# Half of an output projection moved into the attention before it, and the work around the norms reordered

**Profile.** The page is one execution under the profiler, slowest core; times in us unless marked ns, Lnnn a source line. Parts: engine busy times, 40 slices in busy tenths (PEclk is TensorE's granted clock), DMA queues, the critical chain, the costliest instruction groups (busy, mean ns, idle before and its releaser), DMA issues.

```text
span 476.1 us, 8320 instructions
## 1 busy us (share of the span) xinstructions
PE 444.9 (93%) x2408; PEld 297.8 (63%) x2408; DVE 310.5 (65%) x1083; ACT 263.1 (55%) x673; POOL 198.5 (42%) x275
## 2 busy tenths in 40 slices
PE   3999998999999999999999999999899999999992
PEld 2766556766766666766666688744565566666661
DVE  6199677767767868899999625555564366223587
ACT  2544526676667676788878531077942276352122
POOL 2067447777786766711110001027601583132130
PEclk9999998999999999999999999999999999999999
DMA  8990270756845010010000049891110111110032
GB/s 276 216 286 3 46 209 15 108 81 83 116 76 81 23 45 3 1 45 2 2 0 1 3 149 389 296 380 55 58 33 13 33 44 46 57 34 12 23 110 89
DMA packets 35784, 42.15 MB, mean 89 GB/s; under 512 B 10176, under 2 KB 29760, under 8 KB 35232
## 3 DMA queue, kind: packets, MB, share of 16 engines
q1 hardware_dynamic: 34496, 38.58, 31.5%
q0 software_dynamic: 1104, 3.02, 1.8%
q10 hardware_dynamic: 144, 0.07, 0.1%
HBM read 27.22 MB, written 6.04 MB: 70 GB/s over the span
## 4 chain that ended last, share of the span: by engine, by line
PE 64%; DVE 14%; issue 6%; ACT 5%; DMA 4%; POOL 3%; SPq 2%; DVEq 0%; ACTq 0%
PE ps L1591 14%; PE ps L1605 8%; PE ps L1483 6%; PE ps L1266 5%; PE ps L226 4%; PE ps L233 4%; PE ps L1389 4%; PE ps L1338 3%; PE ps L225 3%; PE ps L1302 3%; SPq L401 2%; PE ps L1279 2%; DMA R<-R 2%; DVE EXP L255 2%; DVE R L246 2%
## 5 line engine op out<-in xcount | busy, mean ns | idle before, releaser
L269 POOL TENSOR_SCALAR MB<-MB,ri 128x128 f32<-128x128 f32 (+1 forms) x128 | 70.4, 562 | 34.1 <-DVE ri L261 33.6
L279 ACT ACTIVATE MB<-MB,mx 128x128 f32<-128x128 f32 (+1 forms) x128 | 57.1, 447 | 46.1 <-DVE mx L246 45.9
L246 DVE CUSTOM_DVE_ANT_0 MB<-ps,tables 128x128 f32<-128x128 f32 (+1 forms) x128 | 40.3, 353 | 25.4 <-PE ps L226 25.3
L1591 PE MATMUL ps<-EXP,rope_feat 128*128 x120 | 54.2, 594 | 0.2 <-issue 0.2
L279 ACT ACTIVATE R<-R,mx 128x128 f32<-128x128 f32 (+1 forms) x128 | 49.2, 446 | 9.3 <-DVE mx L246 9.1
L735 DVE TENSOR_TENSOR MB<-MB,ps 128x512 f32<-128x512 f32 x23 | 15.8, 685 | 56.6 <-ACT MB L1243 29.6
L1243 ACT ACTIVATE MB<-ps 128x512 f32<-128x512 f32 x23 | 13.7, 597 | 61.4 <-PE ps L1591 61.3
L255 DVE COPY EXP<-ps 128x384 f32<-128x384 f32 x80 | 43.7, 547 | 2.2 <-PE ps L233 2.2
L882 POOL TENSOR_TENSOR rstd<-ve,half_neg 128x2 f32<-128x2 f32 x12 | 9.2, 769 | 77.8 <-DVE ve L488 77.8
L246 DVE CUSTOM_DVE_ANT_0 R<-ps,tables 128x128 f32<-128x128 f32 (+1 forms) x128 | 39.3, 353 | 2.3 <-issue 1.2
L1591 PEld LDWEIGHTS ps<-EXP,rope_feat 128*128 128x128 f32 x120 | 22.5, 190 | 24.3 <-issue 23.9
(11 more groups left out here) (253 smaller groups left out, 1025.9 us busy)
## 6 DMA issues: line engine op xcount, KB each, us to landing
EXP<-in_w_gu SPq DMA_DIRECT2D x8, 1024.0 KB, 11.3
R<-R SPq DMA_DIRECT2D x64, 64.0 KB, 2.0
EXP<-in_w_dn SPq DMA_DIRECT2D x8, 512.0 KB, 11.8
EXP<-in_w_nope SPq DMA_DIRECT2D x1, 2048.0 KB, 10.5
EXP<-in_w_o SPq DMA_DIRECT2D x1, 2048.0 KB, 14.4
EXP<-xn SPq DMA_DIRECT2D x16, 128.0 KB, 4.6
EXP<-EXP SPq DMA_DIRECT2D x16, 128.0 KB, 4.8
MB<-sorted_rows SPq DMA_DIRECT2D x15, 128.5 KB, 2.0
```

The costliest lines, as they stand in the source:

```text
L246: last = nc.vector.tensor_tensor_reduce(out=c.scr[l % c.scr_depth][:, lo:hi], in0=ps[:, c.banks[l % c.depth], lo:hi], in1=mask[:, lo:hi], ...
L269: last = nc.gpsimd.tensor_scalar(v[:, lo:hi], v[:, lo:hi], ri[:, at, k + q:k + q + 1], 1.0, ALU.mult, ALU.mult)
L279: last = nc.scalar.activation(c.prob[l % c.prob_depth][:, lo:hi], c.scr[l % c.scr_depth][:, lo:hi], ACT.Exp, bias=c.least(l, q), scale=-1. ...
L1591: last = mm_(ps[:, bank, :], rows(k), weight(m, k * 2 * FF + w * FF, FF), start=(k == 0), stop=(k == 1))
```

**Starting point.**

- median of 3 runs: 476.73 us (476.57 to 477.3)
- profiled execution: 478.27 us, span of the core 476.1 us
- granted TensorE clock, mean: 0.994
- PE busy: 444.9 us (93%)
- DVE busy: 310.5 us (65%)
- ACT busy: 263.1 us (55%)
- POOL busy: 198.5 us (42%)
- chain that ended last: PE 64%, DVE 14%, issue 6%, ACT 5%, DMA 4%, POOL 3%

**Task.**

```python
x = L0_attn_hidden_states
xn = _layernorm(x, axis=-1)
s = _L0_attn_ref(xn, ...)          # 16 heads, latent attention, output x @ wo.T
g = _silu(_L0_ffn_ref(xn, ...))    # 16 heads of 16, second attention, keys and values shared
x = x + s * g
xn = _layernorm(x, axis=-1)
s = _L1_attn_ref(xn, ...)          # recurrent layer: W_z, W_h, softplus, cumulative log-sum-exp, norm
g = _silu(_L1_ffn_ref(xn, ...))    # router, one of 8 experts a token, one shared expert
x = x + s * g
```

**Patch.** The projection becomes `attended(k, m)`, one matmul (m of 16) of pair k. Pairs 0 and 1 are computed inside the second attention, one matmul at about every second unit; pair 2 in the attention's tail, between its last products; pair 3 partly before and partly between the transposes of the norm. Pair 0's result is copied to SBUF (`sres`) by ScalarE, since both use bank 7. The scores have three PSUM banks in place of four. The loop over the four iterations is unrolled on VectorE, ScalarE and TensorE (GpSimd keeps its loop), and the memsets that only the looped form had are gone. The Silu of the gate is done in four pieces. VectorE norms pair k-1 while pair k's statistics are on the way; router and recurrent inputs stand in another order and in other banks; ScalarE's softplus of the first half comes ahead of the router gate's exp. The load of the shared expert's weights comes after two experts' in place of five. In the last loop, the recurrent pairs' sum and statistics come at the head of a tile.

```diff
+        sres = R2[:, 6656:7168]
+        OUT_UNITS = ([u for u in range(6, 36) if u % 4 >= 2], [u for u in range(38, 64) if u % 4 >= 2 or u in (45, 53)])
+        OUT_BANKS = (7, 7, 6, 5)
+        KH = (4, 2, 7, 6, 5, 4, 1, 3)
...
-            bank = ps[:, c.banks[l % c.depth], :]
+            bank = ps[:, c.banks[u % c.depth], :]
...
-            if not isinstance(i, int):
-                nc.vector.memset(stand[:, l:l + 1], 0.0)
...
-                   lambda j, b, w: kz[:, j % 2, b * S:b * S + w], by_step(mx), lambda l: probT8[l % 8], (0, 1, 6, 7), scr4, prob4)
-
-        def loop(eng, iters, body):
-
-            body(0, True, False)
-            with eng.Fori(1, iters - 1) as i:
-                body(i, False, False)
-            body(iters - 1, False, True)
+                   lambda j, b, w: kz[:, j % 2, b * S:b * S + w], by_step(mx), lambda l: probT8[l % 8], (0, 1, 6), scr4, prob4)
...
-        KH = (4, 5, 2, 6, 7, 0, 1, 3)
...
-            for e in order[:5]:
+            for e in order[:2]:
...
-            for e in order[5:]:
+            for e in order[2:]:
...
-            loop(dve, 4, bodyg)
-            dve.wait_ge(sem("s_g0"), 1)
+            for i in range(4):
+                bodyg(i, i == 0, i == 3)
+            dve.wait_ge(sem("s_sres"), 1)
 
             for k in range(4):
                 v = slice(2 * k, 2 * k + 2)
+                dve.wait_ge(sem("s_g0"), k + 1)
                 dve.wait_ge(sem("s_sp"), k + 1)
-                link(tt(y[:, v, :], ps[:, 6 + k % 2, :].rearrange("p (t c) -> p t c", t=2), y[:, v, :], ALU.mult))
+                src = ps[:, OUT_BANKS[k], :] if k else sres
+                link(tt(y[:, v, :], src.rearrange("p (t c) -> p t c", t=2), y[:, v, :], ALU.mult))
                 tell(tt(x_res[:, v, :], x_res[:, v, :], y[:, v, :], ALU.add), "s_spr")
+                if k >= 1:
+                    normed_rows(k - 1, 4 + k, "s_xn1")
                 variance(k, x_res)
-                normed_rows(k, 5 + k, "s_xn1")
+            normed_rows(3, 8, "s_xn1")
...
                 if BACK < m <= BACK + 4:
-                    k = m - BACK - 1
-                    variance(k, x2)
-                if BACK + 1 < m <= BACK + 5:
-                    normed(m - BACK - 2)
+                    normed(m - BACK - 1)
...
+                    variance(k, x2)
 
             for m in range(M):
+                early_piece(m)
                 inner_rows(m)
                 if 1 <= m <= EARLY:
                     inner_turned(m - 1)
                 for k in blocks_in(m):
                     row_numbers(k)
-                early_piece(m)
...
+                    if i * gat.U + l == OUT_UNITS[0][-1]:
+                        act.wait_ge(sem("s_sp"), 1)
+                        A(sres, ps[:, 7, :], ACT.Copy).then_inc(sem("s_sres"), 1)
...
-            loop(act, 4, bodyg)
-            act.wait_ge(sem("s_yn"), 2 * 4)
-            A(y[:, :, :], y[:, :, :], ACT.Silu).then_inc(sem("s_g0"), 1)
-
-
-            turned_rows("s_xT1", "s_xnT1")
+
+            for i in range(4):
+                bodyg(i, i == 0, i == 3)
+            for k in range(4):
+                act.wait_ge(sem("s_yn"), 7 + k // 2)
+                A(y[:, 2 * k:2 * k + 2, :], y[:, 2 * k:2 * k + 2, :], ACT.Silu).then_inc(sem("s_g0"), 1)
+
+
+            turned_rows("s_xT1", "s_xnT1", range(6))
...
+            tilde(2)
+            turned_rows("s_xT1", "s_xnT1", (6, 7))
+            tilde(3)
+            act.wait_ge(sem("s_k_sb"), 2)
+            softplus_rows(0)
+            act.wait_ge(sem("s_top"), 1)
+            A(small[:, 18, :], small[:, 16, :], ACT.Exp, scale=-1.0).then_inc(sem("s_gate_exp"), 1)
+            act.wait_ge(sem("s_act1"), 2)
+            softplus_ln(0)
+            tilde(6)
+            tilde(7)
...
+                    for k in range(2):
+                        if u in OUT_UNITS[k]:
+                            attended(k, OUT_UNITS[k].index(u))
                 if last:
                     four_heads(i, 2, 0)
                     four_heads(i, 2, 1)
-                    heads_back(i, 0)
-                    for l in (13, 14, 15):
+                    for l in (13, 14):
                         pe_turn(pe, gat, i * gat.U + l, l, lambda: turned_read(i, l - 2))
                     pe.wait_ge(gat.s_mx, gat.U * 4 - 1)
-                    out_projection(0, 0)
+                    for m in range(2):
+                        attended(2, m)
+                    pe_turn(pe, gat, i * gat.U + 15, 15, lambda: turned_read(i, 13))
+                    heads_back(i, 0)
+                    for m in range(2, 6):
+                        attended(2, m)
                     four_heads(i, 3, 0)
                     four_heads(i, 3, 1)
-                    out_projection(0, 1)
+                    for m in range(6, 9):
+                        attended(2, m)
                     heads_back(i, 1)
-
-            def out_projection(k, q):
-                t = 2 * k + q
-                for n in range(NP):
-                    last = mm_(ps[:, 6 + k % 2, q * D:(q + 1) * D], xcT[:, n, t * P:(t + 1) * P], wo_abs[:, n, :],
-                               start=(n == 0), stop=(n == NP - 1))
-                if q == 1:
-                    last.then_inc(sem("s_sp"), 1)
-            loop(pe, 4, bodyg)
+                    for m in range(9, 2 * NP):
+                        attended(2, m)
+                    pe.wait_ge(sem("s_yn"), 8)
+                    for m in range(NP):
+                        attended(3, m)
+
+            def attended(k, m):
+
+                (q, n), bank = (m // NP, m % NP), OUT_BANKS[k]
+                t = (2 * k + q) * P
+                if m == 0 and k == 0:
+                    pe.wait_ge(sem("s_xbank_read"), NP * NB + 1)
+                if m == 0 and k == 1:
+                    pe.wait_ge(sem("s_sres"), 1)
+                ins = mm_(ps[:, bank, q * D:(q + 1) * D], xcT[:, n, t:t + P], wo_abs[:, n, :], start=(n == 0), stop=(n == NP - 1))
+                if q == 1 and n == NP - 1:
+                    ins.then_inc(sem("s_sp"), 1)
+            for i in range(4):
+                bodyg(i, i == 0, i == 3)
...
-            for k in range(4):
-                if k >= 2:
-                    pe.wait_ge(sem("s_spr"), k - 1)
-                if k >= 1:
-                    for q in range(2):
-                        out_projection(k, q)
-                    turned(2 * k - 2)
-                    turned(2 * k - 1)
-
-
+            turned(0)
+            turned(1)
+            for m in range(NP, 2 * NP):
+                attended(3, m)
+            turned(2)
+            turned(3)
+            pe.wait_ge(sem("s_late"), LATE)
+            pe.wait_ge(sem("s_xnT1"), 2)
+            router((0, 1))
             pe.wait_ge(sem("s_wz"), 32)
-            pe.wait_ge(sem("s_yn"), 8)
             pe.wait_ge(sem("s_xnT1"), 4)
-            pe.wait_ge(sem("s_late"), LATE)
-            recurrent_inputs(0, (0,))
-            recurrent_inputs(1, (1, 2))
-            pe.wait_ge(sem("s_xnT1"), 6)
-            recurrent_inputs(2, (3, 4, 5))
+            recurrent_inputs(0)
+            recurrent_inputs(1)
+            turned(4)
+            turned(5)
+            recurrent_inputs(2)
+            recurrent_inputs(3)
+            router((2, 3))
             turned(6)
             turned(7)
-            recurrent_inputs(3)
+            pe.wait_ge(sem("s_xnT1"), 6)
+            router((4, 5))
             pe.wait_ge(sem("s_xnT1"), NT)
-            recurrent_inputs(4, (6, 7))
+            router((6, 7))
+            recurrent_inputs(4)
             recurrent_inputs(5)
...
-            pe.wait_ge(sem("s_kh_sb"), 4)
-            pe.wait_ge(sem("s_k_sb"), 4)
...
             for m in range(M):
+                if m == 1:
+                    pe.wait_ge(sem("s_kh_sb"), 4)
+                    pe.wait_ge(sem("s_k_sb"), 4)
```

More of the change, by code:

```diff
@@ L95, in recurrent_kernel @@
         mx = sb("mx", [P, 2, 8])
-        stand = sb("stand", [P, 16])
         rs = sb("rs", [P, 2, 8])
@@ L242, in dve_max @@
                 dve.wait_ge(c.s_P, u - c.scr_depth + 1)
-            if not isinstance(i, int):
-                nc.vector.memset(stand[:, l:l + 1], 0.0)
             for q, (lo, hi) in enumerate(((0, P), (P, WIDE))):
                 last = nc.vector.tensor_tensor_reduce(
-                    out=c.scr[l % c.scr_depth][:, lo:hi], in0=ps[:, c.banks[l % c.depth], lo:hi], in1=mask[:, lo:hi], scale=1.0, scalar=BIG,
+                    out=c.scr[l % c.scr_depth][:, lo:hi], in0=ps[:, c.banks[u % c.depth], lo:hi], in1=mask[:, lo:hi], scale=1.0, scalar=BIG,
                     op0=ALU.add, op1=ALU.min, accum_out=c.least(l, q))
@@ L647, in heads_normed @@
                 dve.wait_ge(sem("s_yrecip"), 2 * i + h + 1)
-                tt(y[:, 4 * h:4 * h + 4, ds(i * 4 * HD, 4 * HD)].rearrange("p t (j c) -> p t j c", j=4), v[:, :, :, 0:HD],
+                tt(y[:, 4 * h:4 * h + 4, i * 4 * HD:(i + 1) * 4 * HD].rearrange("p t (j c) -> p t j c", j=4), v[:, :, :, 0:HD],
```

(11 more changed lines are left out.)

**Outcome.** The kernel now needs 1.6% less time.

The changed kernel takes 469.37 us (median of 4 runs, 467.56 to 470.07) against 476.65 us before: ratio 0.9836, 95% interval 0.9803 to 0.987. Timed again it took 468.51 us against 476.79 us (0.9822, 0.9799 to 0.9846). It is 7.3 to 8.3 us faster; 12.8 us had been forecast.

A forecast was written before the change was run, and what follows sets the result against it. TensorE was taken to bound the stretch behind the second attention. Moved pairs -14, a removed wait -0.8, new waits +0.5 and a longer attention +1.5 gave -12.8 us, forecast 464.0 us, range 460 to 469.

The forecast's parts named there:

- That TensorE bounds the part behind the attention: From 270.93 us to the first shared tile at 321.94: TensorE issues back to back, with 0.8 us of idle time.
- half of the projection taken out of it shortens it by about 14 us: Behind the second attention: two pairs of projection tiles, 7.07 us each, leave TensorE's stretch, about 14 us.
- The norms keep up as forecast: Behind the attention: VectorE's four pair steps of 3.4 us end before TensorE has done the first recurrent inputs.
- the lengthening of the attention: Second attention: allowed to grow by 1.5 us (0 to 4), with one score bank fewer.
- TensorE had just enough free time there for two pairs of the projection: Second attention: with 0.22 us of projection a unit, TensorE comes to about 1.07 of about 1.1 us and just fits.
- the price of a unit on TensorE: Second attention: 0.56 us for scores and transposes, with the heads' products an estimated 0.85 us a unit.
- The rival for the same stretch: Second attention: three score banks and scores behind projection matmuls starve VectorE, 15 us, giving 478 us; slower given 0.02.
- the way to a slower kernel: Second attention: in-order TensorE with three banks starves VectorE by 0.25 us at each of 60 units; 478 us, slower 0.02.
- That nothing later takes the gain back: From router result to first shared tile: all come earlier by the same amount, so nothing later should take it back.

**Why the kernel gained 7 to 8 us and not 13.**

- **That TensorE bounds the part behind the attention, and that half of the projection taken out of it shortens it by about 14 us, was right.** From the heads' products for the last group but one to the first shared tile it took 53.7 us before and 38.4 us after: 15.3 us less, with 14.3 forecast. It would have been 1.7 us more, had not eight instructions of recurrent inputs taken 5.38 us at a lowered clock (0.69 in 300 to 305 us), where the next eight take 3.68. The norms keep up as forecast: a pair's step on VectorE is 3.25 us without a wait (3.4 forecast, 4.17 before), and TensorE's next work never waits for it.

- **The step that failed is the lengthening of the attention: 1.5 us forecast, 6.0 us measured.** This is the main cause of the missing gain. The forecast held that TensorE had just enough free time there for two pairs of the projection, and allowed the 1.5 us for one score bank fewer. The stretch from the last product of the first attention to the heads' products for the last group but one grew from 64.6 to 70.6 us. With 30 of the 32 moved matmuls left out, and all else as changed, it was 63.2 us, and the kernel took 460.4 us. So the other edits there (the loop unrolled, without memsets, and three banks) gave 1.4 us, and the matmuls cost 7.4 us: of their 13.2 us only 5.8 us found idle time on TensorE.

- **The term that was mis-sized is the price of a unit on TensorE: 0.85 us estimated, 0.94 us measured.** The forecast took 0.56 us from a place where plain units follow each other, and an estimate for the heads' products. The trace after has eight units in 9.25 us with four projection matmuls of 0.44 us, which leaves 0.94 us for a unit. The trace before already held this price: four units with the heads' products take 3.61 us without a recorded wait, 0.90 us each, and four transposes of 0.41 us once in eight units make it 0.95. The 0.09 us are in the changes between kinds of matmul: three transposes take 0.25 us when a score follows and 0.41 us (239.43 to 239.84) when the heads' products on 32 columns follow. The Trainium skill, "TensorEngine Tiling (Array Packing)", section "Key Properties", says that changing the tiling mode drains TensorE. The trace agrees that there is a gap at both changes: three transposes take 0.41 us before the heads' products and 0.32 us before a projection matmul, which is on the full array as they are; a group of the heads' products takes 0.57 us when a score follows (239.84 to 240.41) and 0.45 us when another group on 32 columns does (272.29 to 272.74). No run took the tiling away, so that the drain's share of the 0.09 us is read and not shown. With 0.94 + 0.22 = 1.16 us a unit TensorE is above the 1.05 us that a unit takes with the matmuls left out (8.41 us for eight) and above the old 1.1 us, and sets the pace alone. Of the 6.0 us, 3.4 are in the 40 units in the middle (43.6 us before, 47.1 after), 1.9 in front of them and 0.7 behind.

- **The rival for the same stretch, three score banks in place of four, is refuted as its cause.** With three banks and the matmuls out of the attention, left out or moved back, the stretch took 63.2 and 63.1 us, under the 64.6 us that four banks took. Whether the bank takes back some of what unrolling gives was not tried. The forecast had named it, together with scores queued behind projection matmuls, as the way to a slower kernel, through VectorE starved for scores. VectorE did wait for scores more often (7.1 us in 23 waits between 206 and 270 us, 2.0 us with the matmuls left out), but because TensorE was full: it is busy for all of the 25 us from 225 to 250 us.

- **That nothing later takes the gain back was wrong, by 1.9 us.** From the first shared tile to the first block of expert rows the kernel took 28.4 us before and 30.3 us after. All that TensorE does comes earlier, but the expert weights can be loaded only when the attention has left its buffers, and at about 390 GB/s they take until 324 us, as they took until 321 us before. Before, the first scatter of token rows was issued at 322.97 us, behind this stream; now it is issued at 311.62 us, within it. A scatter's median from issue to landing went from 2.6 to 5.5 us, VectorE waited 5.58 us for the fourth, TensorE 2.78 us, and the granted clock was at half (0.50 in 326 to 328 us) for the matmuls after the wait. With three of the eight experts' loads left out, this stretch took 27.7 us, the scatters' median was 2.8 us, and the kernel took 465.0 us against 468.5 us on the same chip: the overlap costs 2.6 to 3.5 us. The loss against the kernel before is smaller, as that had waits of 0.24 and 1.99 us of its own there. The Trainium skill, "DMA: Bandwidth & Descriptors", section "Queues, rings and completion order", says that a DMA engine takes packets in turn from all queues that have work. The trace agrees in that the scatters land later while the stream runs, and at about 390 GB/s beside them.

- **The rest of the change is worth little by itself.** With the first two pairs put back behind the attention, the kernel took 474.9 us, 2.5 us less than the kernel before timed beside it (477.4 us). By its trace the attention gains 1.5 us and the part behind it 3.2, but 2.9 us are lost again under the stream of loads, with a wait of 4.09 us for the scatters. In the last loop 1.9 us are won, of which 1.0 is a shorter wait before the last down projection (0.66 us in place of 1.65); which edit does that was not tried.

In sum: -12.8 forecast, +4.5 for the attention, -1.0 for the part behind it, +1.9 for the tiles under the stream, -1.9 for the last loop are -9.3 us in the traces, and -7.3 and -8.3 us in the two timings; the traced execution of the changed kernel was its fastest, and that of the kernel before slower than its timed ones. The forecast's 464 us lies 4.5 to 5.4 us under the measured times, just above the upper end of its range (469 us) in one timing and inside it in the other. That it came so near is in part luck: 2.9 us that it had not forecast, in the last loop and behind the attention, cover a part of the 6.4 us that it missed.

**What to carry to other kernels.**

Free time on an engine is not the window less the sum of its instructions taken from their best places. Price a unit by the distance between the same instruction a whole period apart, changes of kind and all, and in a period in which the engine does not wait; then add the new work, and compare with the pace of the next engine. When work is moved so that a later stage starts sooner, look up what runs unmoved beside it: a stream of loads tied to a buffer's release does not come sooner by itself, and small transfers that used to fall behind it now fall into it. Holding the stream did not help here, since its end was needed next: with the last two experts' loads held behind the scatters the kernel took 472.2 us. With fewer bytes it took 465.0 us.

**What the runs showed of the hardware.**

Indirect scatters of 128 rows land in 5.5 us (median) while a stream of 390 GB/s runs, and in 2.6 us without it; with the stream cut short, in 2.8 us. TensorE's wait of 2.78 us is followed by matmuls at a granted clock of 0.50 (3.50 us for eight that take 1.89 at full clock), so that it costs more than its length; the waits of 1.99 us in the kernel before and of 1.71 us with fewer loads were followed by none. The eight instructions of two recurrent inputs take 5.38 us behind three groups of matmuls of 8 columns in the changed kernel, and 1.96 us for each four with the groups spread; but with the pairs moved back the same groups had no such effect (3.68 us), so narrow matmuls alone don't bring the clock down, and what does is left open.
